# Third expert layer moved into the edge blocks, without gates; last layer's weights cut by ScalarE and VectorE

**Profile.** The page is one execution under the profiler, slowest core; times in us unless marked ns, Lnnn a source line. Parts: engine busy times, 40 slices in busy tenths (PEclk is TensorE's granted clock), DMA queues, the critical chain, the costliest instruction groups (busy, mean ns, idle before and its releaser), DMA issues.

```text
span 1306.0 us, 16464 instructions
## 1 busy us (share of the span) xinstructions
PE 779.7 (60%) x5047; PEld 449.0 (34%) x5047; DVE 941.6 (72%) x1813; ACT 404.0 (31%) x758; POOL 454.3 (35%) x409
## 2 busy tenths in 40 slices
PE   3143888885345701477786671179414159999992
PEld 1042223222231401365555551023203136666661
DVE  5988888887675699799988886853677964444444
ACT  4214444452323113423333310133203014444440
POOL 5402000002000010477777752960000027777761
PEclk9555999997556755689888886588665559999996
DMA  7000000000000000121112212320000001111112
GB/s 196 1 0 2 1 1 1 1 1 0 1 0 1 1 34 0 31 38 38 34 34 35 18 8 59 86 78 1 25 0 32 1 10 25 26 25 25 26 24 102
DMA packets 22539, 33.24 MB, mean 25 GB/s; under 512 B 9787, under 2 KB 14011, under 8 KB 21819
## 3 DMA queue, kind: packets, MB, share of 16 engines
q1 hardware_dynamic: 11835, 24.93, 6.9%
q0 software_dynamic: 10624, 7.30, 4.1%
HBM read 26.97 MB, written 5.22 MB: 25 GB/s over the span
## 4 chain that ended last, share of the span: by engine, by line
DVE 32%; PE 30%; issue 16%; POOL 15%; ACT 3%; DMA 1%; DVEq 1%; POOLq 0%; ACTq 0%; SPq 0%; PEldq 0%
POOL hS L2074 14%; PE ps L1688 9%; PE ps L1700 5%; DVE dn L702 2%; PE ps L1760 2%; PE ps L1741 2%; DVE seg L704 2%; PE ps L1781 2%; DVE hS L749 2%; PE ps L1709 2%; DVE ACC L1358 2%; DVE lnvar L599 1%; DVE XC L596 1%; DVE lnsum L593 1%; PE ps L1869 1%
## 5 line engine op out<-in xcount | busy, mean ns | idle before, releaser
L2074 POOL DMA_INDIRECT hS<-src_rows,dn x176 | 184.8, 1050 | 58.7 <-issue 53.3
L1928 PE MATMUL ps<-arena 128*128 128x320 f32 x352 | 121.3, 507 | 59.7 <-DVE arena L1223 59.7
L2102 POOL DMA_INDIRECT hS<-x_rows,fetch x78 | 76.0, 974 | 214.1 <-DVE fetch L837 190.6
L1688 PE MATMUL ps<-xt,arena 128*128 128x256 f16 x936 | 130.4, 279 | 0.9 <-ACT xt L1466 0.7
L893 DVE SCALAR_TENSOR_TENSOR hS<-ps,sil 128x512 f32<-128x512 f32 x117 | 77.3, 687 | 60.0 <-ACT sil L1472 59.9
L1435 ACT ACTIVATE hS<-ps,ub 128x512 f32<-128x512 f32 x160 | 100.3, 680 | 57.3 <-PE ps L1741 57.3
L1928 PEld LDWEIGHTS ps<-arena 128*128 128x128 f32 x352 | 77.4, 226 | 96.3 <-issue 77.8
L1472 ACT ACTIVATE sil<-ps 128x512 f32<-128x512 f32 x117 | 69.9, 597 | 121.6 <-PE ps L1688 121.6
L1760 PE MATMUL ps<-hS,dn 128*64 128x512 f32 x320 | 91.6, 653 | 24.0 <-DVE hS L749 24.0
L1688 PEld LDWEIGHTS ps<-xt,arena 128*128 x936 | 87.1, 98 | 33.1 <-issue 17.9
L2109 POOL DMA_INDIRECT y_rows<-hS,fetch x78 | 77.0, 988 | 48.1 <-DVE hS L900 35.9
(11 more groups left out here) (426 smaller groups left out, 1591.1 us busy)
## 6 DMA issues: line engine op xcount, KB each, us to landing
arena<-place_rows SPq DMA_DIRECT2D x22, 256.0 KB, 3.4
hS<-src_rows,dn POOLq DMA_INDIRECT x176, 3.0
ACC<-in_up SPq DMA_DIRECT2D x6, 457.5 KB, 5.5
keys<-in_up SPq DMA_DIRECT2D x6, 457.5 KB, 6.3
dn<-in_dn SPq DMA_DIRECT2D x1, 1536.0 KB, 9.2
hS<-x_rows,fetch POOLq DMA_INDIRECT x78, 2.5
y_rows<-hS,fetch POOLq DMA_INDIRECT x78, 2.2
X<-in_x SPq DMA_DIRECT2D x1, 1024.0 KB, 5.4
```

The lines of the kernel that those rows point to most:

```text
L1688: ins = t.matmul(ps[2 * w + n % 2][:, c * SLOT:(c + 1) * SLOT], up3[:, part, bass.ds(expert[0] * PER_E + (w * UP3H + at), P)], xt3[:, i % ...
L1928: ins = t.matmul(ps[6 + b % BANDS][:, 0:BAND * MSG], onehot[:, b % 2, c], spread[:, b % 2, c].rearrange("p w m -> p (w m)"), start=False, ...
L2074: q.indirect_dma_start(gsrc[:, b % GATHERS, c], None, src_rows, bass.IndirectOffsetOnAxis(ap=nodes[:, at:at + 1].bitcast(U32), axis=0)).th ...
L2102: q.indirect_dma_start(got3[:, i % AHEAD, j], None, x_rows, bass.IndirectOffsetOnAxis(ap=fetch[:, 0, at:at + 1].bitcast(U32), axis=0)).the ...
```

**Timings so far.**

| what | us |
|---|---|
| median of 3 runs (1306.32 to 1308.41) | 1306.6 |
| the profiled execution's own time | 1309.01 |
| its span in the trace | 1306.0 |
| TensorE busy | 779.7 (60%) |
| VectorE busy | 941.6 (72%) |
| ScalarE busy | 404.0 (31%) |
| GpSimd busy | 454.3 (35%) |
| hardware DMA queue: 24.93 MB | 6.9% of the span of 16 DMA engines |

**Computes.**

```python
agg = segment_sum(h[src] * alpha, dst) + b_gat      # alpha from a softmax over each node's edges
scores = layernorm(agg).reshape(M, 4, 4).mean(1)    # 4 experts
topk_s, topk_i = top_k(scores, 2)
w = softmax(topk_s)
for ei in range(4):
    g = where(topk_i == ei, w, 0.0).sum(-1)
    hh = gelu(x @ W1[ei] + b1[ei])                  # 64 -> 128
    out = out + g[..., None] * (hh @ W2[ei] + b2[ei])   # 128 -> 64
```

**Modification.** The ungated outputs of the four experts are computed in 16 units (8 groups of 512 positions x 2 pairs of experts), one in each of the blocks 1 to 16. A unit is two up products, two Gelus, a down product for both experts, a copy with bias, four turns back to rows, a copy, and a store to memory (256 KB). The destination rows of the edge blocks, which had four banks of PSUM in turn, have two. After the gates the pairs are loaded back, and VectorE multiplies each expert's rows by its gate and adds them to X. The cuts of the fourth layer's up weights go from GpSimd (three operations a piece) to ScalarE (high part) and VectorE (low part). The masks of the wavelet step are loaded earlier and elsewhere, and its two matrices are made in the other order.

```diff
 (SyncE)
-            for n in range(PIECES):
+            def load_piece(n):
...
-            sp.dma_start(dn3[:].rearrange("p a c -> p (a c)"), a["dn3"]).then_inc(dn3_in, 16)
-            sp.wait_ge(masks_in, 1)
+            for h in range(2):
+                sp.wait_ge(unit_sent[h], 16 * (UNITS // 2))
+            for n in range(2):
+                load_piece(n)
+            sp.dma_start(pair0.rearrange("p t k c -> p (t k c)"), unit_out[0]).then_inc(pair_in[0], 16)
+            for k in range(2):
+                sp.dma_start(pair1[k]..., unit_out[1][:, k * (NT // 2) * P:(k + 1) * (NT // 2) * P]).then_inc(pair_in[1], 16)
             sp.dma_start(maskH, a["maskH"]).then_inc(masks_in, 16)
             for half in range(2):
                 sp.dma_start(maskC[half * C:(half + 1) * C], a["maskC"]).then_inc(masks_in, 16)
+            sp.dma_start(dn3[:].rearrange("p a c -> p (a c)"), a["dn3"]).then_inc(dn3_in, 16)
+            for n in range(2, PIECES):
+                load_piece(n)
 (VectorE)
-                                       ps[2 * half + h][:, :].rearrange("p (c k w) -> p c k w", c=4, k=DSTW),
+                                       ps[h][:, :].rearrange("p (c k w) -> p c k w", c=4, k=DSTW),
...
-            st(v.memset(gate[:], 0.0))
             top2_gates(NT, 4)
-            experts(2, X)
-            v.sem_inc(masks_in, 1)
+            def cut_piece(n):
+                at = slice(n * PIECE, (n + 1) * PIECE)
+                v.wait_ge(high_made, n + 1)
+                v.scalar_tensor_tensor(up3[:, 1, at], piece[n % 2], W_SCALE, up3[:, 0, at], ALU.mult, ALU.subtract).then_inc(piece_cut, 1)
+            def add_gated(part, ts, e):
+                g = bc(gate[:, ts, e:e + 1], [P, ts.stop - ts.start, C])
+                st(v.tensor_tensor(part, part, g, ALU.mult))
+                st(v.tensor_tensor(X[:, ts], X[:, ts], part, ALU.add))
+            for n in range(2):
+                cut_piece(n)
+            v.wait_ge(pair_in[0], 16)
+            for k in range(2):
+                add_gated(pair0[:, :, k], slice(0, NT), k)
+            for n in range(2, 4):
+                cut_piece(n)
+            v.wait_ge(pair_in[1], 32)
+            for h, ts in enumerate(HALVES):
+                for k in range(2):
+                    add_gated(pair1[h][:, :, k], ts, 2 + k)
             layer_norm(X, 1e-6)
...
-            for mat, mask in ((rc, maskC), (rh, maskH)):
+            for mat, mask in ((rh, maskH), (rc, maskC)):
...
+            for n in range(4, PIECES):
+                cut_piece(n)
 (ScalarE)
-            for b in range(BLOCKS):
+            def make_hots(b):
...
+            def gelu_unit(u):
+                for k in range(2):
+                    s.wait_ge(unit_up, 2 * u + k + 1)
+                    if u >= 2:
+                        s.wait_ge(unit_down, u - 1)
+                    s.activation(inner[:, u % 2, k], ps[2 + k][:, :], ACT.Gelu, ...).then_inc(unit_act, 1)
+            def keep_unit(u):
+                s.wait_ge(unit_down, u + 1)
+                if u:
+                    s.wait_ge(unit_turned, u)
+                s.activation(unit_t, ps[4][:, :], ACT.Identity, bias=db2c[:, u % 2:u % 2 + 1]).then_inc(unit_kept, 1)
+            def lay_unit(u):
+                s.wait_ge(unit_turned, u + 1)
+                if u >= 2:
+                    s.wait_ge(unit_sent[u % 2], 16 * (u // 2))
+                s.activation(unit_rows[:, u % 2]..., ps[4][:, :], ACT.Copy).then_inc(unit_laid, 1)
+                s.wait_ge(unit_laid, u + 1)
+                s.dma_start(unit_out[u % 2][:, u // 2 * GN:(u // 2 + 1) * GN], unit_rows[:, u % 2]...).then_inc(unit_sent[u % 2], 16)
+            make_hots(0)
+            gelu_unit(0)
+            for b in range(BLOCKS):
+                if 1 <= b <= UNITS:
+                    keep_unit(b - 1)
+                if b + 1 < BLOCKS:
+                    make_hots(b + 1)
+                if 1 <= b <= UNITS:
+                    lay_unit(b - 1)
+                if b + 1 < UNITS:
+                    gelu_unit(b + 1)
...
-            experts(2)
+            def cut_high(n):
+                s.wait_ge(piece_in[n % 2], 32 * (n // 2 + 1))
+                s.activation(up3[:, 0, n * PIECE:(n + 1) * PIECE], piece[n % 2], ACT.Copy, scale=W_SCALE).then_inc(high_made, 1)
+            for n in range(4):
+                cut_high(n)
             layer_norm()
+            for n in range(4, PIECES):
+                cut_high(n)
 (TensorE)
+            def unit_ups(u):
+                for k in range(2):
+                    if u:
+                        t.wait_ge(unit_act, 2 * (u - 1) + k + 1)
+                    for part in range(2):
+                        at = (2 * (u % 2) + k) * P
+                        ins = t.matmul(ps[2 + k][:, :], up[2][:, part, at:at + P], yT[:, u // 2 * GN:(u // 2 + 1) * GN], ...)
+                    ins.then_inc(unit_up, 1)
+            def unit_downs(u):
+                t.wait_ge(unit_act, 2 * u + 2)
+                if u:
+                    t.wait_ge(unit_laid, u)
+                for k in range(2):
+                    ins = t.matmul(ps[4][k * C:(k + 1) * C, :], dn[2][:, 2 * (u % 2) + k, :], inner[:, u % 2, k], start=True, stop=True)
+                ins.then_inc(unit_down, 1)
+            def unit_turn(u):
+                t.wait_ge(unit_kept, u + 1)
+                for j in range(GT):
+                    ins = t.transpose(ps[4][:, j * P:(j + 1) * P], unit_t[:, j * P:(j + 1) * P], ident[:])
+                ins.then_inc(unit_turned, 1)
             def fetch_dst(b):
...
-                if b >= 2:
-                    t.wait_ge(dst_taken, b - 1)
+                if b:
+                    t.wait_ge(dst_taken, b)
...
             for b in range(BLOCKS):
+                if 1 <= b <= UNITS:
+                    unit_downs(b - 1)
                 if b + 1 < BLOCKS:
                     fetch_dst(b + 1)
                 add_block(b)
+                if 1 <= b <= UNITS:
+                    unit_turn(b - 1)
+                if b + 1 < UNITS:
+                    unit_ups(b + 1)
                 for n in range(2):
                     count_far(FAR_FIRST + 2 * b + n)
...
-            experts(2, T_L2F, READ0[T_WAV])
 (GpSimd)
-            for n in range(PIECES):
-                q.wait_ge(piece_in[n % 2], 32 * (n // 2 + 1))
-                cut(up3[:, :, n * PIECE:(n + 1) * PIECE], piece[n % 2])
-                q.sem_inc(piece_cut, 1)
```

More of the change, by code:

```diff
@@ L237, in build_program @@
         over = sb("over", [P, 8])
+        db2c = sb("db2c", [P, 2])
         counts = sb("counts", [P, 8])
@@ L314, in build_program @@
         rq = hS[0:C, 9:12, :].rearrange("p a n -> p (a n)")
-        maskH = hS[:, 0:2, :].rearrange("p a n -> p (a n)").rearrange("p (t q) -> p t q", t=FT)
-        maskC = hS[:, 2:3, :].rearrange("p a n -> p (a n)").rearrange("p (t q) -> p t q", t=FT)
+        maskH = hS[:, 9:11, :].rearrange("p a n -> p (a n)").rearrange("p (t q) -> p t q", t=FT)
+        maskC = hS[:, 11:12, :].rearrange("p a n -> p (a n)").rearrange("p (t q) -> p t q", t=FT)
         piece = [ACC[:].rearrange("p t c -> p (t c)")[:, 0:PIECE], keys[:, 0:PIECE]]
+        inner = ACC[:].rearrange("p t c -> p (t c)").rearrange("p (s k n) -> p s k n", s=2, k=2)
+        unit_t = comb[:].rearrange("p a t c -> p (a t c)")
+        unit_rows = sil[:].rearrange("p s (t n) -> p s t n", t=GT)
+        pair0 = hS[:, 0:8, :].rearrange("p a n -> p (a n)").rearrange("p (t k c) -> p t k c", t=NT, k=2)
+        pair1 = [z[:].rearrange("p t c -> p (t c)").rearrange("p (t k c) -> p t k c", t=NT // 2, k=2) for z in (Y, XC)]
         hn = hS[:, 0, :].rearrange("p (t k) -> p t k", t=NT)
@@ L339, in build_program @@
         y_rows = nc.dram_tensor("y_rows", [2 * NODES + LISTS * P, C], F32, kind="Internal").ap()
+        unit_out = nc.dram_tensor("unit_out", [2, P, NT * P], F32, kind="Internal").ap()
         place_rows = nc.dram_tensor("place_rows", [BANDS, LIST_ROUNDS * BLK, P], BF16, kind="Internal").ap()
@@ L431, in build_program @@
         lists_cut = sem("lists_cut")
+        unit_up = sem("unit_up")
+        unit_act = sem("unit_act")
+        unit_down = sem("unit_down")
+        unit_kept = sem("unit_kept")
+        unit_turned = sem("unit_turned")
+        unit_laid = sem("unit_laid")
+        unit_sent = [sem(f"unit_sent{h}") for h in range(2)]
+        pair_in = [sem(f"pair_in{h}") for h in range(2)]
+        high_made = sem("high_made")
         places_out = sem("places_out")
@@ L456, in build_program @@
                  q_turned, q_low, q_high, taps_done, taps_read]
-        W_LOADS = 40
+        W_LOADS = 39
         POOL_CONSTS = 30
         PE_EDGES = 16
+        UNITS = 2 * NG
         block = ctx.enter_context(nc.Block())
@@ L502, in _ @@
             sp.wait_ge(pool_const, 1)
-            for m in range(3):
+            load(db2c[:], a["db2"])
+            for m in range(2):
                 e = MOES[m][0]
@@ L545, in _ @@
```

(45 more changed lines are left out.)

**Predicted.** The prediction took TensorE to take over from GpSimd's gathers as the bound of the edge blocks. It summed 1306.6 + 12 (blocks) - 67 (earlier layer norm) + 1 (two later cuts) = 1253 us, range 1234 to 1278.

**After the run.** Faster: a run takes 5.8% less time than it did.

The changed kernel takes 1230.87 us (median of 4 runs, 1228.41 to 1231.85) against 1306.46 us before (4 runs): ratio 0.9416, 95% interval 0.9399 to 0.9433. That is 75.6 us less, where 53.6 were forecast; the time lies 3 us under the lower end of the range.

The account below looks back on a forecast made before the run.

Parts of the forecast that it names:

- Gathers set the pace: In the 22 edge blocks before the change, GpSimd's gathers were said to set the pace, some 10.4 us a block.
- TensorE takes the pace over at about 11 us, +12 us: In the edge blocks, sixteen units of near 3.5 us each make TensorE the pacer, adding an estimated 12 us over the stage.
- The gates lose some 18 us without GpSimd's cuts: Behind the edge blocks, gate steps stretched by GpSimd's weight cutting shrink by some 18 us, so gates stand near 814.
- Cuts 2 and 3 wait for 9.9 MB at 230 GB/s: Behind the gates, these cuts wait for queued pieces landing near 846 us; cuts end near 851, the last pair near 861.
- -67 predicted: Behind the edge blocks the old expert layer goes, so the layer norm, formerly at 928.3 us, starts 67 us earlier.
- 27 us of VectorE's own work there: Behind the gates, VectorE makes eight gating and adding passes of 2.3 us and four cuts of about 2 us.
- Two cuts behind it cost about 1 us net: Behind the start of the layer norm, two remaining cuts of up weights add about 1 us net.

**Why the prediction had the direction and missed the size.**

The main cause of the measured 75.6 us: the third expert layer left the stretch behind the edge blocks, and the blocks took it in without growing, since GpSimd's gathers pace them and not TensorE. With the layer moved alone (GpSimd still cutting) the kernel took 1248.15 us, 57.5 less than before; with the cuts moved alone 1288.58 us, 17.1 less. Both together give 1230.87.

- **"Gathers set the pace": right.** In all seven kernels the 176 gathers follow one another at 0.3 us, and the whole row of them lasts 234.7 to 238.1 us, 10.7 to 10.8 us for the eight of a block (10.4 were predicted). Without any units in the blocks it lasts 235.1 us, with them 234.7. No run changed the gathers themselves; that they pace the blocks is read from these rows.
- **"TensorE takes the pace over at about 11 us, +12 us": wrong, the first step that failed.** The stretch of the blocks shrank by 3.7 us. In the early blocks VectorE works off the gathers' lead, one block in 9.6 us. There TensorE with a unit is busy for 28.8 of 30 us, or 9.2 us a block, which is below that step and below the gathers' 10.7. Its work was put too high in two ways. A unit was priced at 3.5 us, though the terms named for it (four up products at 0.46, two down products at 1 together, turns at 1.5) add to 4.3; it takes 2.7. The up products take 1.02 instead of 1.84, as 0.46 us is the length of one row and the rows overlap, and the turns take 0.60 instead of 1.5, which came from a product with another shape; the down products take 1.08. And TensorE's 8.0 us a block were read at a mean granted clock of 0.89, while it was 1.00 in these blocks with the units; the prediction named a full clock, but took only about half a microsecond off for it (about 11, where 8.0 and 3.5 add to 11.5). With the up products doubled TensorE was busy without a gap in the early blocks, and the time grew by only 4.1 us for 13.9 us of work; in the trace 1.0 us of that growth lies in the blocks.
- **"The gates lose some 18 us without GpSimd's cuts": right.** From the first copy of the sums to the end of the gates 41.8 us became 23.2, 18.6 less. With the cuts back on GpSimd it is 39.4 us, and gating and adding takes 39.4 us too, instead of 19.3. There the Trainium skill helps to read which rows stretch: its page "GPSIMD Engine Reference" (Specifications) says that GpSimd shares its SBUF interfaces with VectorE and contends with two-port modes and with operations of two SBUF inputs. This case's trace agrees for the second kind: an operation with two SBUF inputs on 32 columns takes 3.54 us beside the cuts instead of 0.21, while a sum along rows takes 0.69 us in both. A scalar operation on 128 columns takes 4.15 us instead of 0.23; whether it ran in a two-port mode the trace does not show. Not every row of these kinds is stretched: on 96 columns the operation with two SBUF inputs takes 0.26 us with the cuts and without.
- **"Cuts 2 and 3 wait for 9.9 MB at 230 GB/s": right in mechanism, mis-sized in the rate; the second step that failed.** VectorE does wait for these pieces, 9.1 us. But the loads ran at 286 GB/s between 804 and 840 us, 381 in the best 12 us of it. So the cuts end at 843.2 us, which is 840 counted from the first copy of the sums as in the kernel before, and not 851. This is the 11 us by which the gain of the stretch was under-forecast (-78.2 measured, -67 predicted). The rate was cut below the 277 GB/s that the profile gave, for no reason in a row.
- **"27 us of VectorE's own work there": right.** Gating and adding takes 19.3 us, four cuts 8.2.
- **"Two cuts behind it cost about 1 us net": small, but with the wrong sign.** From the layer norm to the end the kernel takes 2.5 us less. The two cuts fit into a wait of VectorE for the wavelet step's products, which was 7.3 us and is 2.2 now; up to the end of that wait 1.1 us are won, and where the other 1.4 come from is not shown.
- **Not foreseen: the start.** GpSimd's constants begin 11 us late in the changed program, and the store of the node table comes 6.9 us later than before. With instructions of the same sequence and next to no work put back on GpSimd, the stand-still went and the kernel took 1222.89 us, 8.0 less. So the measured gain is about 8 us smaller than the moves themselves are worth, and the cuts on GpSimd cost about 25 us (1248.15 less 1222.89), not 17.

The sum by spans: predicted +12 - 67 + 1 = -54; measured +6.9 - 3.7 - 78.2 - 2.5 = -77.5. Of the 23.5 us between them 15.7 lie in the blocks, 11.2 in the load rate and 3.5 behind, and the late start takes 6.9 back. That the forecast missed its range by only 3 us is in part luck: without the late start it would have missed by about 11.

What stays open: why the gathers took 3.4 us longer in the profiled execution of the kernel before than in that of the changed one, which is nearly all of the 3.7 us by which the blocks shrank (the other five kernels lie between, units or not); and what GpSimd stands still for at the start.

**What to carry to other kernels.**

Work that does not depend on a slow stage can be put into it where the engines that do it aren't the ones that pace it. Look for the engine that never waits from the first to the last row of the stage (here GpSimd, whose gathers take 10.7 us a block); a regular beat alone can belong to another engine (here VectorE's 9.6 us). Price the added work by rows of its own shape, by their busy time divided by their number where rows overlap, and at the granted clock of the stretch in which it will run. A side job on GpSimd can stretch the rows of VectorE beside it, which a share of busy time doesn't show: look for rows of the same shape that differ tenfold. When a change takes instructions out of a program, compare the first microseconds too; they can move for reasons that have nothing to do with the change's work.

**What the runs showed of the hardware.**

GpSimd stood still for 11.4 to 12.0 us before its third constant in the four programs without the cut sequence, and for 0.5 us in the three that had it, even where it worked on two columns. The first loads kept the DMA engines 83% busy over the first 14 us, in the changed program as in the one before, and up to 20 us the profile lists no packet of an instruction queue in either. The Trainium skill, on its page "Runtime: NRT & Kernel Launch" (Instruction fetch mechanics), says that an engine's instructions come in blocks by a DMA queue of its own, and that crossing a block's border is mostly hidden. No run here shows whether such a fetch is what GpSimd waited for.

While VectorE kept its step of 9.60 us (579 to 655 us in the changed kernel), one gather took about 1.65 us in each step, the others mostly 0.95. It began some 0.65 us after the start of VectorE's operation of 2.9 us on the messages each time. That this operation holds the gather up is likely, but no run tested it.

Four turns of 128 x 128 f32 took 0.60 us on TensorE, 0.15 us each, as their rows of 0.27 us overlap. The product with f32 operands and half the columns that had served as their price took 0.22 us of busy time (13.9 us for 64), in a stretch with a mean granted clock of 0.84; the turns ran at 1.00.
